# A language-model tower on one core: the recurrent layer's step reordered, attention maxima 1.5 pairs ahead, and the routing stage double buffered

## The chip, the core and the metric

The kernel runs on one core of one Trainium2 chip. The core has five engines that take their own instruction streams and meet at semaphores: TensorE (PE, matrix products; PEld is its weight load), VectorE (DVE), ScalarE (ACT), GpSimd (POOL) and SyncE (SP), which issues most transfers. The metric is the device time of one launch in microseconds (us), the median of the runs.

## The reference

Eight sequences of 1024 tokens, 128 channels wide, pass through an embedding, a recurrent layer (RWKV: a decayed running softmax over time, then a gated feed-forward part), an adder on nibbles that changes only a few channels, attention that feeds its own output back in, and a mixture of 64 experts with a shared one. Every stage is added to what enters it, and every stage sees the layer norm of that. The core of each:

```python
h = _layernorm(x, ln1_g, ln1_b)
xk = h * att_mix_k + hh * (1 - att_mix_k)
...
rwkv = sr * _wkv(time_decay, time_first, k, v)
x = x + jnp.einsum('btc,dc->btd', rwkv, Wo)
...
kk = jnp.square(jax.nn.relu(kk))
kv = jnp.einsum('bth,ch->btc', kk, Fv)
rkv = jax.nn.sigmoid(jnp.einsum('btc,dc->btd', fr, Fr)) * kv
...
scores = jnp.einsum('bhtd,bhsd->bhts', q, k) * D ** (-0.5)
attn = jax.nn.softmax(scores, axis=-1)
...
gate = (entropy < ENTROPY_THRESHOLD).astype(x.dtype)
deeper = _fractal(out, w_qkv, b_qkv, depth + 1)
return out + gate * deeper
...
return attn_out @ w_out + b_out
...
logits = xf @ gate_w.T
scores = jax.nn.sigmoid(logits.astype(jnp.float32))
top_scores, top_idx = jax.lax.top_k(scores, K)
buf = jnp.zeros((E, CAP, d), dtype=xf.dtype).at[flat_e, pos].set(x_pairs, mode='drop')
...
shared = jax.nn.silu(xf @ sw1) * (xf @ sw3) @ sw2
```

## The kernel before

The launch is a row of stages. Their times in the profiled execution are in the table of the next section. Work is in float32, except for attention's scores, which are made of operands split into bf16 parts. A "wide" tile is one sequence: 128 partitions x 1024 elements. The numbers behind L are lines of the kernel before.

**Recurrent layer** (`stage_rwkv`). A software pipeline of calls `step(f, b, e)` over the eight sequences: f is the sequence in its front part (embedding norm, projections, the running softmax), b the one in its back part (the feed-forward part), e the one whose result gets attention's input norm. Two calls fill it, a loop runs five, three drain it. The same `step` is written for each engine, and the order of the calls in it is the order on that engine. On VectorE it was: `front_norm` (L297), `end_attention`(e) (L386), `back_norm`, `front_args`, `back_mix` (L362 and L364, the mix fk of the back part), `front_wkv` (the scans: the one of L315 waits for ScalarE's copy ks of the keys, L448; the result y is L346), `back_gate` (L371: the product of the gate gateB with the value product; it waits for `kv_done`), `emb_stats`(f+1), `front_out` (L352, x2), `back_nibble`(b) (L378, statistics of the result). TensorE makes, for the back part, four hidden blocks (L490, weights w_fk), then gateB's projection, then, after the last of ScalarE's `squared_relu`, all four value matmuls (weights w_fv) into psum tile B0, and raises `kv_done`. GpSimd gathers the next embeddings and makes the powers (L204 to L219) that turn a variance into a reciprocal deviation; a wait named `rstd_ready` joins them to VectorE and ScalarE. The embedding's needs two powers in sequence, since its output is normalised twice. ScalarE does the normalisations (L435, L445, L454), the exponentials, the gates' sigmoids and the squared relu.

**Attention** (`stage_attention`). Five levels are written; the entropy gate lets two run here. A level has 32 pairs ("slots" s: sequence b, and two of its eight heads), each of 16 steps i. In each step TensorE makes one transposed score tile (L1352) that ScalarE exponentiates (L1241), the products with the values (L1359), and, for a later pair, one "unit" of scores (L1314) that VectorE reduces to maxima (`reduce_unit`, L995: 1.22 us for 128 x 1024). The units of pair s+2 ran in the 16 steps of pair s. When they are all there, `join_groups` and `split_max` (L1002 to L1021) make the pair's maxima, TensorE turns them (the use "m" of the psum tile `misc`), and VectorE copies them (L1026) beside the operands of the scores. `uses_at` tells in which step the tile `misc` serves for what: "m", the projections of a coming sequence ("t0" to "t7", in the table `TM_AT`), the outputs "o0" and "p1". The operands qa and ka of a pair come back from DRAM by transfers that SyncE issues (`load_parts`, L804 and L805): two per pair and half. TensorE's unit 0 and unit 8 wait for them. ScalarE copies the output tile out at steps 0 and 8 (L1225). GpSimd does the split into parts, the values, the squares and the gaps. Before the pairs of a level, a prelude projects the first sequence and makes the units of pairs 0 and 1.

**Routing** (`stage_route`). Steps `step(f, b, r)` over the eight sequences: f in front, b = f-1 in back. TensorE projects attention's output with w_out (`project`: turn a tile, ScalarE's `copy_a`, then `by_token` into psA, L1813), VectorE adds it to the residual (L1634), takes the norm, and multiplies the shared expert's halves (L1658, gT); back: top-2 of the logits, ranks by a product with a triangle of ones, and the place of each token (slot_b, L1732). GpSimd scatters the rows by 16 indirect transfers per sequence (L1614) out of the tiles `rows` (filled by ScalarE, L1786) with the places `slot_b`. It also made H + b_out for the next sequence (`residual`, L1592). There was one pair of `rows` and one `slot_b`, so sequence b's copies waited for the transfers of b-1 (`sent`). The order of the matmuls after gT was: `by_token`(psT, gT) for this sequence, then `turn`(psC) and `project` for the next.

## Time and profile before

| what | us |
|---|---|
| median of 3 runs (3376.95 to 3380.74) | 3380.48 |
| the profiled execution | 3386.61 |
| its span in the profile | 3384.8 |
| recurrent layer, 0 to 543 | 543; VectorE busy 410, TensorE 311, ScalarE 211, GpSimd 208 |
| first prelude of attention, 543 to 619 | 76; VectorE 45, TensorE 53 |
| attention's pairs and second prelude, 619 to 2815 | 2196; TensorE busy 2061, VectorE 1592, ScalarE 1288, GpSimd 757 |
| routing, 2850 to 3145 | 295; VectorE 205, GpSimd 144, TensorE 134 |
| experts, 3145 to 3340 | 195; GpSimd 125, TensorE 104 |
| combining, 3340 to 3385 | 45; DMA engines busy throughout |

A stretch's busy time says which engine fills it. Where none does, as in the recurrent layer and the routing, the end is set by a chain of short works across engines, and the waits of the engine that is busiest show the links. A wait is put down to the engine that came last.

### The profile page before, as it was taken

To read this page: it belongs to the slowest core of one execution; us is meant where nothing else is said; L and a number is where in the kernel's file an instruction comes from. 1 tells how busy PE (TensorE), PEld (TensorE's weight loads), DVE (VectorE), ACT (ScalarE), POOL (GpSimd) and SP (SyncE) were. 2 spreads that over 40 slices of the span, in tenths; PEclk is the share of its full clock that TensorE was granted. 3 is DMA by queue.
4 is the path that set the end of the run, shared out by engine and by line. 5 is a ranking of instruction groups with operands and counts; after the bars stand their busy time and mean duration, and the time that the engine had idled before them with its cause. 6 is when DMAs were issued, how large, how long until landed. Compare 5 with 4: busy or idle time off the path is not lost. (4 is left out here: it accounts for less than half of the span.)

```text
span 3384.8 us, 57908 instructions
## 1 busy us (share of the span) xinstructions
PE 2671.1 (79%) x17373; PEld 1244.5 (37%) x17373; DVE 2341.4 (69%) x4505; ACT 1627.6 (48%) x2841; POOL 1260.7 (37%) x1940
## 2 busy tenths in 40 slices
PE   2767664999999999999779999999999995553461
PEld 1333321344444444444314444444444442332230
DVE  5888855777777777777367777777777762886224
ACT  2535341456565666565516565666656563331110
POOL 4344413324342433343124333333333321455562
PEclk8878785899999999999959999999999997776675
DMA  1500001011010110110010011010110100000436
GB/s 48 187 6 12 6 0 44 20 50 37 30 48 32 37 45 24 47 39 21 3 57 30 30 48 36 33 48 24 45 39 20 52 8 7 23 11 9 109 93 166
DMA packets 138047, 137.40 MB, mean 41 GB/s; under 512 B 39611, under 2 KB 104153, under 8 KB 137728
## 3 DMA queue, kind: packets, MB, share of 16 engines
q1 hardware_dynamic: 127488, 122.28, 11.2%
q0 software_dynamic: 10240, 11.25, 1.2%
q8 instruction: 154, 2.52, 0.3%
q14 instruction: 165, 1.35, 0.1%
HBM read 79.44 MB, written 63.05 MB: 42 GB/s over the span
## 5 line engine op out<-in xcount | busy, mean ns | idle before, releaser
L1241 ACT ACTIVATE s_pt<-s_scoreT 128x512 f32<-128x512 f32 x2048 | 1110.9, 596 | 760.2 <-PE s_scoreT L1352 607.6
L995 DVE TENSOR_REDUCE s_mg<-s_score 128x32 f32<-128x1024 f32 x1024 | 1242.7, 1222 | 263.7 <-PE s_score L1314 233.9
L1359 PE MATMUL s_psV<-s_pt,s_v_aug 128*64 128x512 f32 x4096 | 1070.9, 597 | 1.3 <-ACT s_oT L1225 0.9
L1314 PE MATMUL s_score<-s_ka,s_qa 96*64 96x512 bf16 x4096 | 652.6, 394 | 62.2 <-DMA s_qa<-parts_dram 38.8
L1352 PE MATMUL s_scoreT<-s_qa,s_ka 99*64 99x512 bf16 x4096 | 650.9, 384 | 49.4 <-ACT s_pt L1241 38.2
L1352 PEld LDWEIGHTS s_scoreT<-s_qa,s_ka 99*64 99x64 bf16 x4096 | 239.6, 109 | 601.5 <-ACT s_pt L1241 419.0
L896 POOL TENSOR_TENSOR s_mg<-s_mg,s_mx 128x512 f32<-128x512 f32 x64 | 67.0, 1047 | 1022.4 <-DVE s_mx L1002 1022.4
L1359 PEld LDWEIGHTS s_psV<-s_pt,s_v_aug 128*64 128x64 f32 x4096 | 301.7, 136 | 175.1 <-ACT s_oT L1225 22.3
L1314 PEld LDWEIGHTS s_score<-s_ka,s_qa 96*64 96x64 bf16 x4096 | 247.1, 111 | 278.1 <-DVE s_mg L995 74.5
L1614 POOL DMA_INDIRECT slot_x<-s_rows,s_slot_b x128 | 127.9, 999 | 118.7 <-DVE s_slot_b L1732 79.4
L1927 POOL DMA_INDIRECT pair_y<-s_ye,s_xe x128 | 125.1, 977 | 72.5 <-issue 37.3
L889 POOL TENSOR_TENSOR s_mg<-s_mg 128x256 f32<-128x256 f32 (+4 forms) x320 | 126.1, 394 | 69.7 <-issue 17.9
L861 POOL TENSOR_TENSOR s_parts<-s_qk,s_parts 128x1024 bf16<-128x1024 f32 x32 | 68.0, 2126 | 156.1 <-ACT s_parts L1221 156.1
L889 POOL TENSOR_TENSOR s_sq<-s_sq 128x256 f32<-128x256 f32 (+3 forms) x256 | 109.7, 429 | 38.1 <-issue 2.6
L1982 DVE TENSOR_TENSOR s_gT<-s_sg,s_psH 128x256 f32<-128x256 f32 x32 | 13.5, 421 | 155.3 <-ACT s_sg L1972 155.3
L1295 PE MATMUL s_misc<-s_w_tm,s_xT 128*64 128x384 f32 x512 | 113.0, 523 | 6.3 <-DVE s_qkv L1030 4.7
L994 DVE TENSOR_REDUCE s_all_low<-s_score 128x1 f32<-128x32 f32 x64 | 12.2, 191 | 150.0 <-PE s_score L1314 150.0
L1030 DVE TENSOR_TENSOR s_qkv<-s_misc,s_b_tm 128x384 f32<-128x384 f32 x128 | 71.1, 555 | 64.6 <-PE s_misc L1295 64.3
L1370 PEld LDWEIGHTS s_misc<-ident,s_oT 128*64 128x64 f32 x2048 | 86.0, 140 | 77.0 <-issue 77.0
L1941 PE MATMUL s_psX<-ident,s_xe 128*128 128x128 f32 x128 | 27.4, 353 | 100.4 <-DMA s_w<-in_w 100.4
L490 PE MATMUL s_psB<-s_fk,s_w_fk 128*128 128x512 f32 x128 | 75.7, 743 | 39.0 <-DVE s_fk L364 22.6
L485 PE MATMUL s_psF<-ident,s_den 128*128 128x128 f32 x64 | 15.7, 427 | 102.8 <-DVE s_den L297 102.8
(267 smaller groups left out, 3353.6 us busy)
## 6 DMA issues: line engine op xcount, KB each, us to landing
parts_dram<-s_parts SPq DMA_DIRECT2D x32, 768.0 KB, 3.3
s_ka<-parts_dram SPq DMA_DIRECT2D x128, 96.0 KB
s_qa<-parts_dram SPq DMA_DIRECT2D x128, 96.0 KB
slot_x<-s_empty SPq DMA_DIRECT2D x16, 516.0 KB, 7.0
s_xe<-slot_x SPq DMA_DIRECT2D x32, 258.0 KB, 2.8
pair_y<-s_empty SPq DMA_DIRECT2D x16, 512.0 KB, 7.0
s_ka<-parts_dram SPq DMA_DIRECT2D x128, 64.0 KB
s_qa<-parts_dram SPq DMA_DIRECT2D x128, 64.0 KB
```

The source lines that it names most:

```text
L490: last = pe.matmul(dst[:, bass.ts(h, HALF)], w, src[:, bass.ts(h, HALF)], start=start, stop=stop)
L889: pool.tensor_tensor(tile[:, :, 0:width], tile[:, :, 0:width], tile[:, :, width:2 * width], ALU.add)
L995: dve.tensor_reduce(mg[s % 2][:, i, :], score[:, i % 2, :, :].rearrange("p b n -> p (b n)").rearrange("p (g n) -> p g n", g=GROUPS), AX.X, ...
L1030: dve.tensor_tensor(qkv[:, j, :], misc[:, 0:3 * D], b_tm[:, :], ALU.add).then_inc(misc_free, 1)
L1241: act.activation(pt[:, h, i % 2, :], scoreT[:, h, :], ACT.Exp, scale=SCALE).then_inc(exp_done, 1)
L1295: last = pe.matmul(misc[c * TILE:(c + 1) * TILE, 0:3 * D], xT[:, bass.ts(2 * j + c, TILE)], w_tm[:, :], start=True, stop=True)
L1314: last = pe.matmul(score[c * TILE:(c + 1) * TILE, i % 2, half, :], qa[r][0:KROWS, h, bass.ts(2 * t + c, TILE)], ka[r][0:KROWS, h, bass.ts( ...
L1352: last = pe.matmul(scoreT[c * TILE:(c + 1) * TILE, h, :], ka[p][:, h, bass.ts(2 * t + c, TILE)], qa[p][:, h, bass.ts(th, HALF)], start=Tru ...
L1359: last = pe.matmul(psV[h * VW:(h + 1) * VW, :], v_aug[p][:, t, h, :], pt[:, h, i % 2, :], start=(t == 0), stop=(t == TPB - 1))
L1370: last = pe.matmul(misc[c * TILE:(c + 1) * TILE, j * 2 * OW:(j + 1) * 2 * OW], oT[:, th, bass.ts(2 * j + c, TILE)], used, start=True, stop ...
L1614: pool.indirect_dma_start(out=slot_x, out_offset=bass.IndirectOffsetOnAxis(ap=slot_b[:, k, j:j + 1], axis=0), in_=rows[k][:, j, :], in_off ...
L1927: pool.indirect_dma_start(out=pair_y, out_offset=bass.IndirectOffsetOnAxis(ap=xe[r][:, u, D:ROW].bitcast(I32), axis=0), in_=ye[r][:, u, :] ...
```

## The change

**Recurrent layer.** The two powers for the embedding become one instruction on 16 columns, the second variance being worked out on VectorE in one more small instruction. `back_nibble` moves from the end of a step to the next step, behind `front_norm`, and `end_attention` to behind `back_norm`; `emb_stats` now stands ahead of `back_gate`. TensorE's four value matmuls go into psum tile F1, and the first three are made between the hidden blocks and around the gate's projection, so that one is left after the last squared relu. For that ScalarE makes the front's gate and the copy of the values ahead of all four squared relus. The end sequence's normalisation of X_tok on ScalarE goes behind hB. GpSimd makes the nibble norm's power and the sum emb + x2 at the start of a step instead of at its end, and `front_out` waits for that sum.

```diff
-                    pool.tensor_tensor(r[:, :], veps[LN_EMB][:, :], exponent[:, :], ALU.pow)
+                    pool.tensor_tensor(rs_emb[:, :, :].rearrange("p a t -> p (a t)"),
+                                       veps_emb[:, :, :].rearrange("p a t -> p (a t)"), exponent[:, :], ALU.pow)
...
-                    pool.tensor_tensor(v[:, :], v[:, :], exponent[:, :], ALU.pow)
...
                     if e is not None:
-                        end_attention(e)
+                        back_nibble(e)
                     if b is not None:
                         back_norm(b)
+                    if e is not None:
+                        end_attention(e)
...
+                        if emb_next:
+                            emb_stats(f + 1)
                     if b is not None:
                         back_gate(b)
                     if f is not None:
-                        if emb_next:
-                            emb_stats(f + 1)
                         front_out(f)
-                    if b is not None:
-                        back_nibble(b)
...
-                        for j in range(HID // P):
-                            hidden_block(j, b)
+                        hidden_block(0, b)
+                        hidden_block(1, b)
+                        if f is not None:
+                            pe.wait_ge(gate_ready, f + 1)
+                        for j in range(2):
+                            hidden_block(j + 2, b)
+                            value_block(j, b)
                         pe.wait_ge(relu_out, 4 * b + 3)
                         shifted(B1, TO_FR, hB).then_inc(fr_done, 1)
+                        value_block(2, b)
                         pe.wait_ge(relu_out, 4 * b + 4)
-                        for j in range(HID // P):
-                            last = wide(B0, w_fv[:, j, :], hidden[:, j, :], start=(j == 0), stop=(j == HID // P - 1))
-                        last.then_inc(kv_done, 1)
+                        value_block(3, b).then_inc(kv_done, 1)
```

VectorE, the end of the recurrent loop's body and the start of the next step, before (L346 is y, L371 the product with the gate, L352 x2, L378 the nibble sum):

```order
L346 TENSOR_TENSOR s_y<-s_num,s_den 128x1024
L371 TENSOR_TENSOR s_rk<-s_gateB,s_psB 128x1024
L305 ISA
L287 BN_STATS s_stats<-s_emb 128x6 x8
L290 BN_AGGR s_mv<-s_stats 128x2 x8
...
L352 TENSOR_TENSOR ACC<-s_x,s_psF 128x1024
...
L378 ISA
L378 TENSOR_TENSOR H_tok<-ACC,s_psB 128x1024
```

and after (the same y, L371, L352 and L378; L415 is the loop's branch, L295 the next front's norm):

```order
L344 TENSOR_TENSOR s_y<-s_num,s_den 128x1024
L303 ISA
L281 BN_STATS s_stats<-s_emb 128x6 x8
L284 BN_AGGR s_mv<-s_stats 128x2 x8
...
L371 TENSOR_TENSOR s_rk<-s_gateB,s_psF 128x1024
L352 TENSOR_TENSOR ACC<-s_x,s_psF 128x1024
L281 BN_STATS s_stats<-ACC 128x6 x8
...
L290 TENSOR_SCALAR s_veps<-s_mv 128x8
L415 REGISTER_ALU
L415 COMPARE_AND_BRANCH
L295 TENSOR_SCALAR s_den<-s_emb,s_mv,s_rs_emb 128x128 x8
L378 TENSOR_TENSOR H_tok<-ACC,s_psB 128x1024
```

The statistics of the embedding moved ahead of the product with the gate, and the nibble sum moved past the loop's branch, behind the first instructions of the next front.

**Attention.** The units run 1.5 pairs ahead (`AHEAD` = 8 steps and a pair) rather than 2: units 8 to 15 of pair s+1 in steps 0 to 7 of pair s, units 0 to 7 of pair s+2 in steps 8 to 15. The prelude makes 8 units of pair 1, not 16. Joining the maxima moves from step 1 to step 7, their split from step 3 to 8, and what follows them (turn, copy, raising the gaps) likewise; two of the projections' places in `misc` move too. GpSimd's work in a pair starts with the output sum, the staging and the squares, and does gaps, split and room later.

```diff
-TM_AT = {1: {9: 0, 13: 1, 14: 2, 15: 3}, 2: {9: 4, 13: 5}, 3: {4: 6, 6: 7}}
+TM_AT = {1: {9: 0, 11: 1, 13: 2, 15: 3}, 2: {9: 4, 13: 5}, 3: {4: 6, 6: 7}}
+AHEAD = STEPS // 2
...
+    pair, j = (s + 1, i + AHEAD) if i < AHEAD else (s + 2, i - AHEAD)
+    return (pair, j) if pair < SLOTS else None
...
-    if s < SLOTS - 1 and i == 8:
+    if s < SLOTS - 1 and i == 10:
         uses += ["m"]
...
-                        if i == 1 and with_max(s):
-                            join_groups(s + 1)
...
-                        if i == 3 and with_max(s):
+                        if i == AHEAD - 1 and with_max(s):
+                            join_groups(s + 1)
+                        if i == AHEAD and with_max(s):
                             split_max((p + 1) % PAIRS, s + 1)
...
-                    for i in range(STEPS):
+                    for i in range(AHEAD):
                         reduce_unit(1, i, level)
...
-                        if i == 4 and with_max(s):
+                        if i == 12 and with_max(s):
                             raise_gaps(s + 1, level)
```

VectorE at the start of a level's first pair, before (L995 reduces a unit, L1002 joins the maxima, L1014 to L1021 split them):

```order
L995 TENSOR_REDUCE s_mg<-s_score 128x32
L1002 TENSOR_REDUCE s_mx<-s_mg 128x16
L1004 TENSOR_TENSOR s_all_low<-s_all_low,s_mx 128x1
...
L995 TENSOR_REDUCE s_mg<-s_score 128x32
...
L995 TENSOR_REDUCE s_mg<-s_score 128x32
L1014 TENSOR_SCALAR s_mparts<-s_mx 128x16
L1016 SCALAR_TENSOR_TENSOR s_mrest<-s_mx,s_mparts 128x16
L1019 CAST s_mparts<-s_mrest 128x16
L1021 TENSOR_TENSOR s_mparts<-s_mrest,s_mparts 128x16
```

and where the same work stands after, in steps 7 and 8 of that pair (L1003 a unit, L1010 the join, L1022 to L1029 the split, L1002 the first unit's lowest score):

```order
L1003 TENSOR_REDUCE s_mg<-s_score 128x32
L1010 TENSOR_REDUCE s_mx<-s_mg 128x16
L1012 TENSOR_TENSOR s_all_low<-s_all_low,s_mx 128x1
...
L1002 TENSOR_REDUCE s_all_low<-s_score 128x1
L1003 TENSOR_REDUCE s_mg<-s_score 128x32
L1022 TENSOR_SCALAR s_mparts<-s_mx 128x16
L1024 SCALAR_TENSOR_TENSOR s_mrest<-s_mx,s_mparts 128x16
L1027 CAST s_mparts<-s_mrest 128x16
L1029 TENSOR_TENSOR s_mparts<-s_mrest,s_mparts 128x16
```

Between join and split there were two units before (steps 2 and 3), and one unit now, the first of pair s+2 with its extra reduction of L1002; the join itself comes right behind the last unit of its pair.

**Routing.** `rows` and `slot_b` exist twice, each with its own `sent`. GpSimd's sum with b_out is gone: VectorE adds H_tok itself, and TensorE adds b_out into psA with a product of the identity behind each of the eight token tiles. TensorE turns the next sequence's tile (`turn_a`) ahead of `by_token`(psT), so that ScalarE's `copy_a` can run beside it. ScalarE fills `rows` at the start of its step and stages the next tile before the copy xfT.

```diff
-                    by_token(psA, aT, w_out[:, :], D).then_inc(projected, 1)
+                    for j in range(TPB):
+                        pe.matmul(psA[:, bass.ts(j, D)], aT[:, bass.ts(j, P)], w_out[:, :], start=True, stop=False)
+                        last = pe.matmul(psA[:, bass.ts(j, D)], ident[:, :], b_out[:, :], start=False, stop=True)
+                    last.then_inc(projected, 1)
...
                         pe.wait_ge(shared_g, f + 1)
+                        if f < BATCH - 1:
+                            turn_a(f + 1)
                         by_token(psT, gT, w_s2[:, :], D).then_inc(shared_out, 1)
-                        if not (isinstance(f, int) and f == BATCH - 1):
+                        if f < BATCH - 1:
                             project(f + 1)
```

TensorE in a routing step from the ranks to the next projection, before:

```order
L1825 MATMUL s_ps_rank<-s_sel,s_before 128x512
L1826 MATMUL s_ps_rank<-s_cum,s_ones 128x512
L1813 MATMUL s_psT<-s_w_s,s_gT 128x128 x8
L1803 MATMUL s_psC<-ident,s_acs 128x128 x8
L1813 MATMUL s_psA<-s_w_out,s_aT 128x128 x8
```

and after, where the last two rows then come seven more times:

```order
L1823 MATMUL s_ps_rank<-s_sel,s_before 128x512
L1824 MATMUL s_ps_rank<-s_cum,s_ones 128x512
L1796 MATMUL s_psC<-ident,s_acs 128x128 x8
L1806 MATMUL s_psT<-s_w_s,s_gT 128x128 x8
L1816 MATMUL s_psA<-s_w_out,s_aT 128x128
L1817 MATMUL s_psA<-s_b_out,ident 128x128
```

The turn of the next tile (psC) now stands ahead of the shared expert's product (psT), and each token tile of psA has a second product behind it.

## Rows read from the trace of the kernel before

**Rows 1.** Windows view, attention's pairs: window, us, busy us per engine, clock, DMA.
```profile
619.00:2815.00 2196.00, 2060.94 (x15111) 917.37 (x15107) 1592.19 (x2590) 1287.63 (x2391) 756.61 (x1425) 0.97 0.10 34
```

**Rows 2.** VectorE's waits, recurrent layer: waiting line, releaser, us, times, longest.
```profile
DVE s_rk L371 <- PE s_psB L490: 50.4, 8, 21.8
...
DVE s_pp L315 <- ACT s_ks L448: 23.9, 8, 10.8
```

**Rows 3.** VectorE's timeline, one step: start, duration, what, [idle before, releaser].
```profile
289.23 1.22 DVE L371 TENSOR_TENSOR s_rk<-s_gateB,s_psB 128x1024 f32<-128x1024 f32 x1 [5.38 <-PE s_psB L490]
...
301.21 1.11 DVE L297 TENSOR_SCALAR s_den<-s_emb,s_mv,s_rs_ln 128x128 f32<-128x128 f32 x4 [0.30 <-issue]
```

**Rows 4.** Groups of the recurrent layer by line: busy us, mean ns, idle before.
```profile
L490 PE MATMUL s_psB<-ACC,s_w_fv 128*128 128x512 f32 x128 | 56.2, 592 | 0.0
...
L204 POOL TENSOR_TENSOR s_rs<-s_veps,s_exponent 128x8 f32<-128x8 f32 x8 | 13.4, 1675 | 159.6 <-DVE s_veps L293 159.6
```

**Rows 5.** VectorE's timeline in the recurrent layer's first steps and its drain.
```profile
26.70 2.14 DVE L297 TENSOR_SCALAR s_den<-s_emb,s_mv,s_rs_ln 128x128 f32<-128x128 f32 x8 [6.03 <-POOL s_nb L215]
...
88.14 2.29 DVE L315 TENSOR_TENSOR_SCAN s_pp<-s_decay,s_ks 128x1024 f32<-128x1024 f32 x1 [7.17 <-ACT s_ks L448]
...
482.58 1.23 DVE L362 TENSOR_TENSOR s_rk<-s_hB 128x1024 f32<-128x1024 f32 x1 [4.48 <-ACT s_hB L454]
```

**Rows 6.** Waits of TensorE in the attention stage.
```profile
PE s_score L1314 <- DMA s_qa<-parts_dram: 38.8, 16, 5.6
```

**Rows 7.** TensorE's timeline, attention: a wait for a load, one for VectorE.
```profile
2639.16 0.62 PE L1314 MATMUL s_score<-s_ka,s_qa 96*64 96x512 bf16 x4 [1.72 <-DMA s_qa<-parts_dram]
...
2715.98 0.62 PE L1314 MATMUL s_score<-s_ka,s_qa 96*64 96x512 bf16 x4 [1.16 <-DVE s_mg L995]
```

**Rows 8.** ScalarE's timeline, attention: output copies at both ends of periods.
```profile
668.45 0.60 ACT L1225 ACTIVATE s_oT<-s_psV 128x512 f32<-128x512 f32 x1
...
709.07 0.60 ACT L1225 ACTIVATE s_oT<-s_psV 128x512 f32<-128x512 f32 x1
...
2618.96 0.60 ACT L1225 ACTIVATE s_oT<-s_psV 128x512 f32<-128x512 f32 x1
...
2654.97 0.60 ACT L1225 ACTIVATE s_oT<-s_psV 128x512 f32<-128x512 f32 x1
...
2719.24 0.60 ACT L1225 ACTIVATE s_oT<-s_psV 128x512 f32<-128x512 f32 x1 [0.43 <-PE s_psV L1359]
...
2750.00 0.60 ACT L1225 ACTIVATE s_oT<-s_psV 128x512 f32<-128x512 f32 x1 [0.43 <-PE s_psV L1359]
...
2777.17 0.60 ACT L1225 ACTIVATE s_oT<-s_psV 128x512 f32<-128x512 f32 x1
...
2801.35 0.60 ACT L1225 ACTIVATE s_oT<-s_psV 128x512 f32<-128x512 f32 x1
```

**Rows 9.** VectorE's timeline in the prelude of attention's first level.
```profile
599.28 19.05 DVE L995 TENSOR_REDUCE s_mg<-s_score 128x32 f32<-128x1024 f32 x16
```

**Rows 10.** VectorE's timeline in two routing steps: residual, product gT.
```profile
2970.65 1.22 DVE L1634 TENSOR_TENSOR s_h<-s_h,s_psA 128x1024 f32<-128x1024 f32 x1 [2.89 <-PE s_psA L1813]
...
2992.21 1.21 DVE L1658 TENSOR_TENSOR s_gT<-s_sg,s_psA 128x1024 f32<-128x1024 f32 x1
...
3068.08 1.22 DVE L1634 TENSOR_TENSOR s_h<-s_h,s_psA 128x1024 f32<-128x1024 f32 x1 [3.72 <-PE s_psA L1813]
...
3086.73 1.21 DVE L1658 TENSOR_TENSOR s_gT<-s_sg,s_psA 128x1024 f32<-128x1024 f32 x1
```

**Rows 11.** TensorE's timeline in the first of these routing steps.
```profile
2994.77 3.78 PE L1813 MATMUL s_psT<-s_w_s,s_gT 128*128 128x128 f32 x16 [1.80 <-DVE s_gT L1660]
...
3001.37 2.05 PE L1813 MATMUL s_psA<-s_w_out,s_aT 128*128 128x128 f32 x16 [1.11 <-ACT s_aT L1761]
```

**Rows 12.** GpSimd's timeline in the routing: its residual sum, and a late scatter.
```profile
2987.75 2.37 POOL L1592 TENSOR_TENSOR s_h<-H_tok,s_b_out 128x1024 f32<-128x1024 f32 x1
...
3118.20 0.99 POOL L1614 DMA_INDIRECT slot_x<-s_rows,s_slot_b  x1 [2.72 <-ACT s_rows L1786]
```

187 lines of the change are left out of this document (86 added, 101 removed).

## The prediction, made before the result was known

> **What bounds the kernel now.** I read the table of stretches first: 2196 of 3385 us lie in the attention's pairs, where TensorE is busy 2061 us and at 0.97 of its full clock [rows 1]. There only what makes TensorE wait, or what it need not do, counts. In the recurrent layer and the routing no engine is busy throughout, so a chain across engines sets the end; there I read the waits of VectorE, the engine busiest in both, and in each stage one step of its timeline. In the recurrent layer VectorE waits 50.4 us for the value product (L371) and 23.9 us for the copy of the keys (L315) [rows 2]. In attention TensorE waits 38.8 us for operands coming back from DRAM [rows 6]. In the routing one pass leads from the residual sum to gT on VectorE and from gT to the next psA on TensorE [rows 10, 11]. The experts and the combining stage are not touched.
>
> The profiled execution took 3386.6 us, 6.1 more than the median of 3380.5. All sums are made against it, and the result is scaled by 3380.5/3386.6 = 0.998.
>
> **Recurrent layer: -43.**
> *The value product.* Of the 50.4 us at L371 the longest, 21.8, is in the drain, so 28.6 lie in seven steps, 4.1 each. Two things move ahead of that wait. The statistics of the embedding: the 11.98 us from L371 to the next front [rows 3] hold three sums of 1.22, three sets of statistics and 0.30 of idle time, so 2.7 a set. And the value matmuls: 56.2 us for eight sequences is 7.0 each [rows 4], of which three quarters, 5.3, now stand before the last squared relu. 8.0 is more than 4.1, and more than the 5.4 of the step shown, so I let all 28.6 go. If TensorE gets no earlier, since it waits for the same squared relus, only the statistics count: at most 2.5 x 7 = 17.5, and 11 stay.
> *The copy of the keys.* 10.8 of the 23.9 us are in the first step [rows 2] and 7.2 in the second [rows 5]; neither has a sequence in e, so `back_nibble` adds nothing there. The other 5.9 us, in six steps, meet a `back_nibble` of 2.7 + 1.2 = 3.9 us that now stands between: they go.
> *The new wait.* `end_attention` needs GpSimd's power of statistics that come only one `back_norm` earlier, where it had a whole front before. A power takes 1.675 us [rows 4], with two small ones about 2.5 us, against 2.14 us for eight normalising instructions like those of L297 [rows 5]: 0.25 a step, +1.5 in six. VectorE's `back_norm` is the cover; without it the wait would cost up to 2.5 x 6 = 15. Queued behind this wait stand `front_args` and all of the running softmax.
> *The drain.* The 4.5 us at L362 for hB [rows 5] go, as the X_tok normalisation leaves its way and `back_nibble` fills it; the interleaved value matmuls and the power made early are worth 0 to 5.3 more. I take 6.6 in all, near the row.
> *The start.* The 6.0 us wait for the embedding's two powers [rows 5] shrinks. One 16-column power is 1.675 us if columns cost nothing and 3.35 if they cost all; four small instructions go. I take 3.3 over the first two steps, bounds 0 and 6.
> Sum: -28.6 - 5.9 + 1.5 - 6.6 - 3.3 = -43.
>
> **Attention: -62.**
> *Waits for operands.* TensorE waits at the first unit of a pair that uses operands of the sequence just projected: 16 waits, 38.8 us, two of them in the preludes and 5.6 long each [rows 6]. The other 14, 27.7 us, come once a sequence; the last of them took 1.72 [rows 7]. Units that start 8 steps later leave their load 15 us more, and the longest wait is 5.6. The full price is read from the periods in which they fall. The last is 2654.97 - 2618.96 = 36.01 us [rows 8], or 34.29 without its wait; the fourteen sum to 518.7, the first being 40.62 [rows 8], and 518.7 - 14 x 34.29 = 38.6. So 10.9 us lie beside the waits themselves, in pairs whose TensorE had just stood still. I take 38.6; the lower end is 0, if half a pair does not free them.
> *Waits for VectorE.* In the first pair of a sequence join and split sit among units, and TensorE waits for the maxima: 14 such waits of 0.6 to 1.16 us [rows 7], 10.7 together. With join and split in steps 7 and 8, away from the projections, I let them go: -10.7.
> *The prelude.* 16 units there run at VectorE's pace, 19.05/16 = 1.19 us each [rows 9]. Eight fewer save 9.5 a level, 19 in two. They are made up in the last pairs, which had none: a pair with units takes 2750.00 - 2719.24 = 30.76, one without 2801.35 - 2777.17 = 24.18 [rows 8], so a unit costs 0.41 there and eight cost 3.3 a level. -19.1 + 6.6 = -12.5.
> The later join, turn, copy and raising of the gaps I cost at nothing: from split to the end of the pair are seven steps of some 1.9 us, and the maxima are wanted only in the next pair. Uncovered, they are the slower rival below.
>
> **Routing: -6.**
> *GpSimd's residual sum goes.* In a step where it (2.37 us [rows 12]) lies beside VectorE's back part, residual sum to gT takes 2992.21 - 2970.65 = 21.56 us; in one where it does not, 3086.73 - 3068.08 = 18.65 [rows 10]. 2.9 in five steps: -14.5. The end on the other side is 0, if the difference is chance.
> The Trainium skill, "SBUF — State Buffer", "Who interferes with whom", says that VectorE and GpSimd share one pair of ports under an exclusive lock; by that a lock held for the whole 2.37 us would make it at most 11.9, 2.6 less than the rows give.
> *The bias on TensorE.* After gT, TensorE made 16 passes for psT (3.78 us, 0.236 each), 8 for psC, waited 1.11 for the copy, and made 16 for psA (2.05, 0.128 each) [rows 11]: 8.65 here, 8.2 on the average of the steps. The two prices stand near 2 to 1, as the two levels of its clock do; the engine had idled before psT and worked on psT and psC before psA. Now 8 + 16 + 32 = 56 passes follow one another, the copy hidden by psT. If 16 to 24 of them run at the slow price as before, that is 16 x 0.236 + 40 x 0.128 = 8.9 to 24 x 0.236 + 32 x 0.128 = 9.8, taken 9.4. +1.2 x 7 = +8.8 with rounding. All slow it would be 56 x 0.236 = 13.2.
> *The first projection* has 16 more passes and no cover: 2.05 to 3.78, +2.8.
> *Two sets of rows and places.* Only the last steps wait for them: 2.72 us at GpSimd [rows 12] and some 0.4 before: -3.1. Elsewhere another wait ends later.
> Sum -14.5 + 8.8 + 2.8 - 3.1 = -6.
>
> **The sum.** -43 - 62 - 6 = -111: 3275.6 for the profiled execution, 3270 for the median.
>
> **The rivals.**
> *Split maxima delay TensorE in every pair.* The join comes directly behind a pair's last unit, then one unit with an extra reduction, then the split: the burst that cost up to 1.16 us in 14 pairs [rows 7] now comes in all 62. For it: less slack between join and split. Against it: only one sequence in four pairs showed it when projections stood beside it. At 0.6 us it is 62 x 0.6 = 37: 3307.
> *The value wait stays in part* (+11, above): 3281.
> *The bias passes run at the slow price* since the turn comes first and the work is broken there: 3.8 x 7 = +27: 3297.
> *Half a pair does not free the loads*, so the change does not do what it says (+38.6): 3308.
> *Slower.* The same burst, but with the path join, split, turn, copy late for its users, so that the next pair's scores wait for it. It decides from 111/62 = 1.8 us in each of 62 pairs, over one and a half times the longest wait of that kind [rows 7]; then the time is above 3380.
> *More gain:* the start at its full 6 us, the drain at its upper end and nothing given back in the last pairs: 18 less, 3252.
>
> **How the numbers follow.** Chances: the forecast 0.62, with 3255 to 3290 as its own range; maxima in every pair 0.11; value wait in part 0.07; slow bias passes 0.08; loads not freed 0.05; slower rival 0.05, of which 0.01 ends near no change; more gain 0.02. The range, 3252 to 3312, reaches to the first four rivals and leaves out the slower one and the tails. About 0.2% is what a measurement of this kernel can tell from no change: faster by more than that 0.95, within it 0.01, slower 0.04.
>
> **What the profile after would show.** Recurrent layer 500 us long, with L371's waits nearly only in the drain and the L315 waits only in the first two steps. Attention's pairs 2.7% shorter, with no waits of units for operands outside the preludes, 9.5 us less of prelude. Routing's step some 1.7 us shorter before gT and 1.2 longer behind it. The forecast is wrong if TensorE waits for VectorE in every pair, if the scores wait for the maxima, or if GpSimd or ScalarE turns up as the releaser in the recurrent step, which then keeps its length.

## The result, and the profile after

| | us | against the kernel before |
|---|---|---|
| before, median (4 runs, 3376.95 to 3382.91) | 3380.61 | |
| after, median (4 runs, 3409.72 to 3421.38) | 3412.17 | ratio 1.0099, 95% interval 1.0078 to 1.0121 |
| forecast | 3270, range 3252 to 3312 | 0.967 |

The change made the kernel 1% slower, where 3.3% faster was forecast. Spans of the profiled executions: 3384.8 before, 3419.6 after; the latter is the slowest of its four runs (3421.38), 9 us above the median. The two traces cut at the same events (TensorE's first output of attention as ScalarE copies it, the first and the last output copy of the pairs, TensorE's first turn of the routing, the residual sums of sequences 0 and 7, the experts' first turn) give:

| stretch | before | after | difference | forecast |
|---|---|---|---|---|
| recurrent layer, up to attention's first copy | 544.66 | 511.55 | -33.1 | -43 |
| first prelude and half a pair, up to the first output copy | 90.74 | 81.19 | -9.6 | |
| the pairs and the second prelude | 2177.29 | 2258.36 | +81.1 | |
| attention together | 2268.03 | 2339.55 | +71.5 | -62 |
| between attention and routing | 30.31 | 32.46 | +2.2 | 0 |
| routing, up to the experts' first turn | 302.43 | 297.26 | -5.2 | -6 |
| experts and combining | 239.37 | 238.78 | -0.6 | 0 |

The other stretches moved the way that was forecast, the recurrent layer by 10 us less. Attention ended 133 us from its forecast, on the other side. The windows view over the whole attention stage, before and then after (window, its us, busy us of PE, PEld, DVE, ACT and POOL with their counts, granted clock, DMA share, GB/s):

```profile
544.66:2812.69 2268.03, 2111.88 (x15282) 928.29 (x15282) 1636.35 (x2636) 1294.07 (x2403) 778.38 (x1454) 0.96 0.10 35
511.55:2851.10 2339.55, 2136.37 (x15282) 902.46 (x15282) 1735.53 (x2636) 1294.41 (x2403) 779.35 (x1454) 0.95 0.10 34
```

VectorE is busy 1736 us where it was 1636: 99 more for the same 2636 instructions. TensorE's waits in the same stage after the change, answering to [rows 6] (engine, line, releaser: us in total, times, longest):

```profile
PE s_misc L1329 <- DVE s_qkv L1038: 82.4, 28, 3.0
...
PE s_score L1322 <- DVE s_mg L1003: 13.6, 33, 1.0
PE s_score L1322 <- DMA s_qa<-parts_dram: 11.2, 2, 5.6
```

The waits for operands are gone but for the two in the preludes, as forecast. A new one stands in their place: 28 times, twice in each of seven sequences and in both levels, TensorE waits 2.7 to 3.0 us at L1329, the turn m of the maxima, for VectorE's bias sum L1038. VectorE's and GpSimd's timelines at the first of them (start, duration, what, idle before) show where it comes from:

```profile
627.33 1.22 DVE L1003 TENSOR_REDUCE s_mg<-s_score 128x32 f32<-128x1024 f32 x1
628.63 1.99 DVE L1022 TENSOR_SCALAR s_mparts<-s_mx 128x16 bf16<-128x16 f32 x1
630.70 0.18 DVE L1024 SCALAR_TENSOR_TENSOR s_mrest<-s_mx,s_mparts 128x16 f32<-128x16 f32 x1
630.95 1.95 DVE L1027 CAST s_mparts<-s_mrest 128x16 bf16<-128x16 f32 x1
632.97 0.18 DVE L1029 TENSOR_TENSOR s_mparts<-s_mrest,s_mparts 128x16 bf16<-128x16 f32 x1
633.32 1.22 DVE L1003 TENSOR_REDUCE s_mg<-s_score 128x32 f32<-128x1024 f32 x1 [0.17 <-issue]
634.46 0.55 DVE L1038 TENSOR_TENSOR s_qkv<-s_misc,s_b_tm 128x384 f32<-128x384 f32 x1
```

```profile
627.07 1.05 POOL L903 TENSOR_TENSOR s_mg<-s_mg,s_mx 128x512 f32<-128x512 f32 x1 [10.72 <-DVE s_mx L1010]
...
628.47 2.13 POOL L868 TENSOR_TENSOR s_parts<-s_qk,s_parts 128x1024 bf16<-128x1024 f32 x1
630.74 2.13 POOL L870 TENSOR_TENSOR s_qk<-s_qk,s_parts 128x1024 f32<-128x1024 f32 x1
633.01 2.13 POOL L872 TENSOR_TENSOR s_parts<-s_qk,s_parts 128x1024 bf16<-128x1024 f32 x1
```

Two instructions on 16 columns take 1.99 and 1.95 us. Each starts just after one of GpSimd's three subtractions of `split` and ends with it (628.47 + 2.13 = 630.60; 630.74 + 2.13 = 632.87). The two between them, L1024 and L1029, start 0.04 us ahead of a subtraction and take 0.18. The trace has the same in all 28 places: L1022 and L1027 end within 0.04 us of the end of the subtraction that they meet. Step 8 of pairs 4b+1 and 4b+2 is where GpSimd splits the projected operands, and it is the step into which `split_max` was moved. Behind it on VectorE stands the bias sum of t0 (t4 in pair 4b+2), and the turn m in step 10 needs the psum tile `misc` that this sum frees. TensorE's timeline there, and windows of the whole core (columns as above; the last window is the half pair from an output copy to the next at another of the 28 places):

```profile
635.15 0.22 PE L1329 MATMUL s_misc<-ident_bf,s_mparts 128*48 128x128 bf16 x1 [2.68 <-DVE s_qkv L1038]
```

```profile
632.50:635.20 2.70, 0.05 (x1) 0.08 (x1) 2.46 (x5) 0.00 (x0) 2.49 (x2) 1.00 0.00 0
637.00:639.00 2.00, 2.00 (x8) 0.64 (x6) 0.59 (x2) 0.31 (x1) 1.18 (x2) 0.50 0.04 6
908.51:929.66 21.15, 17.86 (x131) 7.49 (x129) 18.57 (x27) 10.20 (x19) 10.10 (x12) 1.00 0.15 51
```

Behind the first standstill TensorE works at a granted clock of 0.50, the lower of its two levels. This does not happen every time: of the 28 halves with a wait, 17 show a mean granted clock below full (0.85 to 0.93) and 11 show 1.00, as the half from 908.51 does, whose wait is 2.96 us. Worked out from these means, the 17 hold 89 us at the lower level, which costs 44 us more than full speed would. ScalarE copies outputs in steps 8 and 0. The halves from step 8 of pairs 4b+1 and 4b+2 to step 0 of the next pair hold the new waits and show the whole price (they answer to [rows 8]):

```profile
625.79 0.60 ACT L1233 ACTIVATE s_oT<-s_psV 128x512 f32<-128x512 f32 x1
648.63 0.60 ACT L1233 ACTIVATE s_oT<-s_psV 128x512 f32<-128x512 f32 x1
664.83 0.60 ACT L1233 ACTIVATE s_oT<-s_psV 128x512 f32<-128x512 f32 x1
686.90 0.60 ACT L1233 ACTIVATE s_oT<-s_psV 128x512 f32<-128x512 f32 x1
```

and before:

```profile
686.35 0.60 ACT L1225 ACTIVATE s_oT<-s_psV 128x512 f32<-128x512 f32 x1
...
726.33 0.60 ACT L1225 ACTIVATE s_oT<-s_psV 128x512 f32<-128x512 f32 x1
```

648.63 - 625.79 = 22.84 us and 686.90 - 664.83 = 22.07; before, such halves took 686.35 - 668.45 = 17.90 and 726.33 - 709.07 = 17.26 [rows 8]. The sixteen of the first kind in both levels add up to 338.95 us (281.45 before), those of the second kind to 340.61 (266.85): +57.5 and +73.8, +131 in 28 places, 4.7 each on the mean: 3.3 where the clock stays full, 4.8 to 6.3 where it falls. The waits of 82.4 us and the 44 of the clock are 127 of the 131. The halves between, from step 0 to step 8 of pairs 4b+2, which held the waits for operands before, went from 291.57 to 255.73: -35.8. Two of these sixteen lie in the last sequences, had no such wait, and grew by 2.7 us each with the units that are now made up there; the other fourteen lost 41.3.

### The profile page after: what moved, and what is told of

The parts are those of the page before. It is cut to its first block and busy times, and to the rows that moved or that the text cites. A ratio compares the mean times of both kernels' runs of the same rounds, so it can differ in the third digit from the quotient of the medians.

```text
span 3419.6 us, 58055 instructions
## 1 busy us (share of the span) xinstructions
PE 2706.1 (79%) x17501; PEld 1239.3 (36%) x17501; DVE 2430.9 (71%) x4513; ACT 1628.0 (48%) x2841; POOL 1239.5 (36%) x1892
## 5 line engine op out<-in xcount | busy, mean ns | idle before, releaser
L1003 DVE TENSOR_REDUCE s_mg<-s_score 128x32 f32<-128x1024 f32 x1024 | 1243.4, 1222 | 367.9 <-PE s_score L1322 338.0
L1360 PEld LDWEIGHTS s_scoreT<-s_qa,s_ka 99*64 99x64 bf16 x4096 | 231.2, 110 | 610.9 <-ACT s_pt L1249 485.4
L1367 PEld LDWEIGHTS s_psV<-s_pt,s_v_aug 128*64 128x64 f32 x4096 | 293.3, 138 | 191.6 <-ACT s_oT L1233 21.8
L1322 PEld LDWEIGHTS s_score<-s_ka,s_qa 96*64 96x64 bf16 x4096 | 239.0, 112 | 241.3 <-DVE s_mg L1003 50.8
L879 POOL TENSOR_TENSOR ACC<-ACC,X_tok 128x256 f32<-128x256 f32 x64 | 46.5, 726 | 492.0 <-DVE X_tok L1052 492.0
L903 POOL TENSOR_TENSOR s_mg<-s_mg,s_mx 128x512 f32<-128x512 f32 x64 | 67.1, 1048 | 431.1 <-DVE s_mx L1010 431.1
L887 POOL COPY s_v_aug<-s_qkv 128x256 f32<-128x256 f32 x64 | 25.6, 400 | 283.3 <-DVE s_qkv L1038 161.5
L1038 DVE TENSOR_TENSOR s_qkv<-s_misc,s_b_tm 128x384 f32<-128x384 f32 x128 | 71.1, 555 | 74.0 <-PE s_misc L1303 73.8
L212 POOL TENSOR_TENSOR s_rs<-s_veps,s_exponent 128x8 f32<-128x8 f32 x24 | 52.5, 2186 | 130.7 <-DVE s_veps L290 130.7
```

The source lines that it names most:

```text
L1003: dve.tensor_reduce(mg[s % 2][:, i, :], score[:, i % 2, :, :].rearrange("p b n -> p (b n)").rearrange("p (g n) -> p g n", g=GROUPS), AX.X, ...
L1038: dve.tensor_tensor(qkv[:, j, :], misc[:, 0:3 * D], b_tm[:, :], ALU.add).then_inc(misc_free, 1)
L1322: last = pe.matmul(score[c * TILE:(c + 1) * TILE, i % 2, half, :], qa[r][0:KROWS, h, bass.ts(2 * t + c, TILE)], ka[r][0:KROWS, h, bass.ts( ...
L1360: last = pe.matmul(scoreT[c * TILE:(c + 1) * TILE, h, :], ka[p][:, h, bass.ts(2 * t + c, TILE)], qa[p][:, h, bass.ts(th, HALF)], start=Tru ...
L1367: last = pe.matmul(psV[h * VW:(h + 1) * VW, :], v_aug[p][:, t, h, :], pt[:, h, i % 2, :], start=(t == 0), stop=(t == TPB - 1))
```

## The experiments

The theory: GpSimd's split holds up VectorE's split of the maxima by some 3.6 us, the bias sum queued behind it is late, the turn m waits for the tile that this sum frees, and TensorE then runs slowly. The rivals: the later join leaves too little slack by itself; or the loss lies in what the stages do to one another. Unless said otherwise the ratios are to the kernel before, run beside them on the same chip (3382 to 3383 us).

**One stage at a time.** `att_only` has attention changed and the rest as before; `att_before` has the reverse (no diff: the functions of the one kernel in the other).

> The attention stage as changed; recurrent layer and routing as before. Theory 1 (all of the loss is in attention): from the two traces attention's prelude and pairs take 81 us more in the pairs and 9.7 less in the first prelude, so 3380.6 + 72 = about 3452. Rival (the stages disturb one another, for instance a later start of the pairs shifts transfers): the sum of this run's and the next one's differences from the kernel before misses +31.6 by more than 6 us.

> Recurrent layer and routing as changed; attention as before. Theory 1: -33 in the recurrent layer and -5 in the routing, so 3380.6 - 38 = about 3342, faster than both kernels. Rival: above 3350, if part of these gains rests on the changed attention.

Measured: 3457.5 us, ratio 1.0225 (1.0207 to 1.0242), and 3332.9 us, ratio 0.985 (0.983 to 0.9869). +75.3 and -49.3 add up to +26 where both together gave +31.6: within the 6 us, but not by much. All of the loss is in attention. The gain of `att_before` is 11 us larger than expected, and that is for the most part not the change's: its pairs, with the code of before, took 2169.0 us in its profiled execution against 2177.3. The waits for operands account for 3.6 of these 8.3 us (35.2 us in 16, where 38.8 in 16 stood in [rows 6]); the rest stays open.

**GpSimd's split moved out of the way** (`split_late`):

```diff
-                    if start is not None:
-                        split(level * PROJECTIONS + (start // 2 + 1))
                     if with_max(s):
                         room_of(s + 1, level)
+                    if start is not None:
+                        split(level * PROJECTIONS + (start // 2 + 1))
```

> The changed kernel, but GpSimd makes the split of the projected operands behind the room of the next pair (around step 13) instead of right after the gaps (step 8). Theory 1: VectorE's split of the maxima is held up 3.6 us by GpSimd's split in step 8, the bias sum of t0 or t4 stands behind it on VectorE, the turn m waits for the psum tile that this sum frees, and TensorE, having stood 3 us, comes back at a lower granted clock; with the collision gone the 28 waits of 82.4 us go, and the first halves of pairs 4b+1 and 4b+2 return from 20.5 to 23.6 us to 17.9 and 17.3: 57 + 74 = 131 less, about 3281. Theory 2 (a join at step 7 and a turn at step 10 leave too little slack anyway): the waits stay near 80 us, the time above 3390. Theory 3 (the waits go, but the loads then come late since the split does): waits of units for operands of 5 us in 14 places, about 3350.

Measured: 3283.2 us, ratio 0.9715 (0.9695 to 0.9734). Of 131 us, 129 came back, by moving two lines on an engine that is a third busy. VectorE's split in this kernel, at the place shown above, and GpSimd's first subtraction:

```profile
627.18 0.17 DVE L1022 TENSOR_SCALAR s_mparts<-s_mx 128x16 bf16<-128x16 f32 x1
627.43 0.17 DVE L1024 SCALAR_TENSOR_TENSOR s_mrest<-s_mx,s_mparts 128x16 f32<-128x16 f32 x1
627.68 0.17 DVE L1027 CAST s_mparts<-s_mrest 128x16 bf16<-128x16 f32 x1
627.93 0.17 DVE L1029 TENSOR_TENSOR s_mparts<-s_mrest,s_mparts 128x16 bf16<-128x16 f32 x1
```

```profile
636.46 2.14 POOL L868 TENSOR_TENSOR s_parts<-s_qk,s_parts 128x1024 bf16<-128x1024 f32 x1
```

and TensorE's waits in its attention stage:

```profile
PE s_score L1322 <- DMA s_qa<-parts_dram: 11.4, 2, 5.8
PE s_misc L1329 <- DVE s_mparts L1029: 9.1, 2, 4.6
```

The split of the maxima ends at 628.10 instead of 633.15 us; 1.45 of this is the earlier first output copy (591.29 instead of 592.74), the other 3.6 are the collision. The turn waits nowhere but in the two preludes, and the loads, which now start later, are still in time. In none of the pairs does the mean granted clock of a half fall below full any more. Theories 2 and 3 fall. The join at step 7, the turn at step 10 and units 1.5 pairs ahead are sound.

**The queue behind it** (`t_at_8`): the collision stays, the bias sums of t0 and t4 go ahead of it.

```diff
-TM_AT = {1: {9: 0, 11: 1, 13: 2, 15: 3}, 2: {9: 4, 13: 5}, 3: {4: 6, 6: 7}}
+TM_AT = {1: {8: 0, 11: 1, 13: 2, 15: 3}, 2: {8: 4, 13: 5}, 3: {4: 6, 6: 7}}
```

> The changed kernel, but the projections t0 and t4 are in step 8 instead of 9, so that their bias sum stands ahead of the split of the maxima on VectorE. The collision with GpSimd stays. Theory 1: VectorE's split still takes some 4 us, but TensorE no longer waits for the bias sum; what stays is what VectorE owes in reduced units, 0.5 to 1.5 us in 28 places, 14 to 42 us, with or without a fall of the clock: 3295 to 3330. Theory 2 (VectorE's lateness itself is what TensorE waits for): the waits only change their name, 70 us or more of them, above 3390.

Measured: 3368.6 us, ratio 0.995 (0.9934 to 0.9966): 44 less than the changed kernel (which ran beside other runs of the kernel before, so such differences carry some 2 us), where 82 to 117 were expected, a miss. The wait did change its name in part:

```profile
PE s_misc L1329 <- DVE s_mparts L1029: 58.5, 30, 4.6
...
PE s_score L1322 <- DVE s_mg L1003: 26.7, 62, 1.0
```

Two of the thirty, 9.1 us, are the preludes'; the 28 in the pairs are some 1.8 us each.

I had overlooked that the turn reads the split maxima themselves. The halves with the new waits sum to 317.06 and 319.97 us. Against `split_late` (282.95 and 268.89) 85 us of loss stay and against the changed kernel 43 are gone: a third of the loss was the bias sum's place in the queue, two thirds are there as soon as the split itself is late.

**Which forms are held up** (`forms`): the same values by other instructions, GpSimd's split left where it is.

```diff
-                    dve.tensor_scalar(mparts[:, 0, :], mx[:, r, :], -1.0, None, ALU.mult)
+                    dve.scalar_tensor_tensor(out=mparts[:, 0, :], in0=mx[:, r, :], scalar=-2.0, in1=mx[:, r, :],
+                                             op0=ALU.mult, op1=ALU.add)
...
-                    dve.tensor_copy(mparts[:, 1, :], mrest[:, :])
+                    dve.tensor_reduce(mparts[:, 1, :], mrest[:, :].rearrange("p (t o) -> p t o", o=1), AX.X, ALU.max)
```

> The changed kernel with two of the four small instructions of split_max in another form, same values: L1022 is a scalar_tensor_tensor of the maxima with themselves (-2 m + m) instead of a tensor_scalar, L1027 a tensor_reduce over an axis of one element instead of a copy. GpSimd's split stays in step 8 beside them. In the changed kernel's trace these two took 1.99 and 1.95 us where GpSimd's subtractions ran, 0.24 and 0.19 elsewhere. Theory 1 (a lock on shared ports, taken for whole instructions; by the Trainium skill, "SBUF — State Buffer", "Who interferes with whom", tensor_scalar and cast take the pair, two SBUF inputs take its read side, tensor_reduce never does): L1022 still takes about 2 us in 28 pairs, L1027 falls to 0.2 and the wait of the turn from 2.9 to about 1.1 us: 28 x 1.8 = 50 less and up to 28 x 1.1 of clock, 3331 to 3362. Theory 2 (GpSimd's traffic slows every small instruction of VectorE alike): both stay near 2 us, time as the changed kernel's, 3412.

Measured: 3413.0 us, ratio 1.0089 (1.0066 to 1.0112): no gain, so the expected time was missed. The timeline of VectorE and of GpSimd at the first place tells why:

```profile
627.29 2.00 DVE L1022 SCALAR_TENSOR_TENSOR s_mparts<-s_mx 128x16 bf16<-128x16 f32 x1
629.36 0.17 DVE L1025 SCALAR_TENSOR_TENSOR s_mrest<-s_mx,s_mparts 128x16 f32<-128x16 f32 x1
629.61 0.17 DVE L1028 TENSOR_REDUCE s_mparts<-s_mrest 128x16 bf16<-128x16 f32 x1
629.85 1.71 DVE L1030 TENSOR_TENSOR s_mparts<-s_mrest,s_mparts 128x16 bf16<-128x16 f32 x1
```

```profile
627.12 2.13 POOL L868 TENSOR_TENSOR s_parts<-s_qk,s_parts 128x1024 bf16<-128x1024 f32 x1
629.40 2.13 POOL L870 TENSOR_TENSOR s_qk<-s_qk,s_parts 128x1024 f32<-128x1024 f32 x1
```

The reduction runs in 0.17 us in the middle of GpSimd's second subtraction, here and in all 28 places, so "everything small is slow" falls. The block went on to the next instruction that has two operands in SBUF, the on-chip memory that both engines read (L1030, 1.71 us, up to 629.40 + 2.13 = 631.53). The form that a tensor_scalar was turned into, with two operands, waits as the tensor_scalar did. By the Trainium skill, "SBUF — State Buffer", "Who interferes with whom", whoever of VectorE and GpSimd issues first holds the shared ports for a whole instruction, against a tensor_scalar, a cast or two operands in SBUF, and never against a reduction. The traces agree: tensor_scalar (1.99) and cast (1.95) in the changed kernel's, the two forms with two operands (2.00 and 1.71) and the reduction (0.17) in this one.

**GpSimd's order of before** (`pool_order`): gaps first, output sum last, otherwise the changed kernel. The body of GpSimd's pair is that of the kernel before; the core of it:

```diff
+                    if with_max(s):
+                        gaps(s + 1, level)
                     if p == 0:
...
-                    if s > 0:
-                        add_output((s - 1) % PAIRS, (s - 1) // PAIRS, use(level, s, "p1") + 1)
```

> The changed kernel with GpSimd's order within a pair as in the kernel before: gaps first, then values, squares, room, staging, split and the output sum. With the join in step 7 the gaps wait there, and all that follows comes later; the split lies behind the room, past step 12. Theory 1 (the loss is the meeting of GpSimd's split with VectorE's split of the maxima, however it is avoided): no waits of the turn, about split_late's 3283. Rival (values and squares behind the gaps come too late for their users): waits for the values or at the join of the keys, some us in each of 14 to 62 pairs, 3300 to 3400.

Measured: 3296.0 us, ratio 0.9741 (0.9719 to 0.9763). The split lies late here too, and the loss is gone but for 13 us against `split_late`; so theory 1 holds in the main, but not its "no waits": the profile has 28 waits of the turn for the bias sum of 12.3 us in all, 0.4 each, where `split_late` has none. In this order GpSimd's squares meet VectorE's split of the maxima: in some 28 pairs three of its four instructions take 0.50 to 0.57 us. They are the pairs with these waits: the same meeting with shorter partners (0.61 us and less). So what matters is less the one order or the other than where the split falls; the new order with a late split is the better one.

**The recurrent layer.** `xtok_late` moves the e sequence's normalisation of X_tok on ScalarE behind the exponentials:

```diff
-                    if e is not None:
-                        act.wait_ge(rstd_ready[LN_ATT], e + 1)
-                        normalize(LN_ATT, lambda j: X_tok[:, e * TPB + j, :], lambda j: H_tok[:, e * TPB + j, :])
                     if f is not None:
                         for k, buf in enumerate((e1b, e2b, ratio)):
...
                         act.activation(vs[:, :], F0[:, :], ACT.Copy).then_inc(kv_copied, 1)
+                    if e is not None:
+                        act.wait_ge(rstd_ready[LN_ATT], e + 1)
+                        normalize(LN_ATT, lambda j: X_tok[:, e * TPB + j, :], lambda j: H_tok[:, e * TPB + j, :])
```

> The changed kernel, but ScalarE normalises X_tok behind the exponentials, the gate and the copy of the values, not ahead of the exponentials. In the trace after the change VectorE waits 1.6 us in six steps for the exponentials (9.6 in all), which stand behind a normalisation of 3.2 us that itself waits for GpSimd's power. Theory 1: these six waits go and nothing takes their place: 9 to 10 less than the changed kernel, about 3402. Rival: the 3.2 us now stand ahead of the squared relus, the hidden blocks and the value product follow later, and the wait at the product with the gate, which has 1.0 us to spare, comes back with 2.2 us in seven steps: 10 less and 13 to 15 more, about 3416.

> The two mends together: GpSimd's split behind the room of the next pair, and X_tok's normalisation behind the exponentials. They lie in different stages, so the sum should hold: split_late's 3283 plus what xtok_late gives against the changed kernel: 3273 by theory 1 of xtok_late, 3287 by its rival. Either is faster than both kernels.

Measured: 3406.5 us, ratio 1.0065 (1.0048 to 1.0082), and with both mends 3282.1, ratio 0.9708 (0.9691 to 0.9724). In the traces the recurrent layer went from 511.55 to 506.29 us. VectorE's waits there, in the changed kernel:

```profile
DVE s_rk L371 <- PE s_psF L485: 22.2, 2, 20.4
DVE s_pp L313 <- ACT s_ks L448: 15.8, 2, 10.7
DVE s_bb L328 <- ACT s_e2b L459: 9.6, 6, 1.6
...
DVE ACC L352 <- PE s_psF L532: 1.7, 2, 1.1
```

and in `xtok_late`:

```profile
DVE s_rk L371 <- PE s_psF L485: 22.9, 2, 20.2
DVE s_pp L313 <- ACT s_ks L448: 16.4, 2, 11.2
DVE ACC L352 <- PE s_psF L532: 4.8, 7, 1.3
```

The 9.6 us of waits for the exponentials went, 3.1 came back at L352 and not at L371, where the rival had put it, and the layer was 5.3 us shorter: between the two expectations. The 5.3 rest on the traces; the ratios' intervals of this kernel and the changed one overlap. Both mends together have the lowest median of all kernels here; that they beat `split_late` alone (3283.2) rests on the trace too (recurrent layer 506.1 us for 511.2), as the medians' ranges overlap.

**The interleaved value matmuls** (`values_last`):

```diff
                         for j in range(2):
                             hidden_block(j + 2, b)
-                            value_block(j, b)
...
-                        value_block(2, b)
                         pe.wait_ge(relu_out, 4 * b + 4)
+                        for j in range(3):
+                            value_block(j, b)
                         value_block(3, b).then_inc(kv_done, 1)
```

> The changed kernel, but the first three value matmul blocks stand together after the gate's projection, ahead of the last squared relu's wait, so nothing is interleaved with the hidden blocks. It prices the interleaving. Theory 1 (as predicted, the interleaving takes up to 5.3 us of matmuls out of the wait of L371): TensorE worked without a break from 258.2 to 272.2 in the step shown, so blocks moved within this stretch cost only where a hidden block then waits for a squared relu: 0 to 3.5 us later, 1.0 of it hidden, in seven steps: 0 to 18 more, with waits at L371 back. Rival (TensorE is bound by the squared relus, the statistics alone hide the wait): within 3 us of the changed kernel.

As the diff shows, the three blocks stand behind the wait for the last squared relu, not ahead of it: all four value products are where they were before the change, so this run undoes the whole of that part of it but the psum tile F1. Measured: 3416.7 us, ratio 1.0103 (1.0086 to 1.0119), which by itself can't be told from the changed kernel's 1.0099; the trace can. The recurrent layer took 517.44 us instead of 511.55, +5.9, in the lower part of theory 1's 0 to 18, where the rival allowed 3. But theory 1's mechanism missed, since the wait at L371 did not come back in the steps:

```profile
DVE s_rk L371 <- PE s_psF L485: 24.2, 2, 21.6
```

Both are near the drain, 2.0 us longer than in the changed kernel; another 3.1 us came at L352.

**The bias passes** (`no_bias`), b_out left out:

```diff
-                        pe.matmul(psA[:, bass.ts(j, D)], aT[:, bass.ts(j, P)], w_out[:, :], start=True, stop=False)
-                        last = pe.matmul(psA[:, bass.ts(j, D)], ident[:, :], b_out[:, :], start=False, stop=True)
+                        last = pe.matmul(psA[:, bass.ts(j, D)], aT[:, bass.ts(j, P)], w_out[:, :], start=True, stop=True)
```

> The changed kernel without the eight products that add b_out in each projection of the routing; b_out is left out of the result, and nothing stands in its place. It prices the bias passes: by the prediction 16 passes of 0.128 us in seven steps and 1.9 to 3.8 in the first, 16 to 18 us less than the changed kernel if all of them lie on the path: about 3395. If TensorE's clock makes the 16 at the slow price it is 7 x 3.8 + 3.8 = 30 less, about 3382. Rival: they lie beside other work, under 5 us.

Measured: 3398.1 us, ratio 1.0048 (1.0032 to 1.0065): 14 less than the changed kernel by the medians, 17 by the ratios. From the first to the last residual sum it took 191.7 us. Nine profiled executions with the changed kernel's routing took 202.95 to 210.84 there, so the passes cost 11 to 19 in seven steps, in which 7 x 2.05 = 14.4 lies, plus about 2 in the first projection. They lie on the path, at about the fast price: 7 x 3.8 = 26.6 for the slow one is outside.

## Why the prediction was wrong, point by point

**The step that failed** is the last one of the attention part: "The later join, turn, copy and raising of the gaps I cost at nothing". They cost 131 us. I had asked whether the maxima are in time for the next pair, and they are. I had not laid the moved instructions beside what the other engines do in step 8 of pairs 4b+1 and 4b+2. GpSimd's timeline of the kernel before has it: three subtractions, 6.7 us in a row, right behind ScalarE's copy of the parts in step 8 of such a pair (its output copy is at 668.45 in [rows 8]):

```profile
669.90 2.13 POOL L861 TENSOR_TENSOR s_parts<-s_qk,s_parts 128x1024 bf16<-128x1024 f32 x1 [4.30 <-ACT s_parts L1221]
672.17 2.13 POOL L863 TENSOR_TENSOR s_qk<-s_qk,s_parts 128x1024 f32<-128x1024 f32 x1
674.45 2.13 POOL L865 TENSOR_TENSOR s_parts<-s_qk,s_parts 128x1024 bf16<-128x1024 f32 x1
```

The change itself then ties the two together. In its order of GpSimd's work the gaps stand ahead of the split, and they wait for the join of the maxima (L903 above: 10.72 us of idle time). In all 28 places GpSimd's split starts 1.55 us after the end of the join that VectorE's own split follows too; its input from ScalarE had been ready for 1.1 to 1.4 us. Whether the split alone, without this wait, would have slipped past was not run.

In the order after the change it can be seen that the bias sum of t0 stands behind `split_max` on VectorE, and that the turn m is the next user of `misc`. And I had quoted the very rule on the shared ports, but only for the residual sum that the change removes from GpSimd, not for the small instructions that it moves beside GpSimd's work.

**The slower rival** was the right direction and nearly the right path (join, split, turn late for its users). Its price was read off the wrong rows: 1.16 us of burst in [rows 7] in every pair, with 1.8 us in each of 62 pairs as the point from which it decides. It was 4.7 us in 28 pairs, 131 in all, against the 111 that the rest was to be worth and the 99 that it was. TensorE waited in the same pair, for the tile that the bias sum holds, and not in the next pair's scores. The chance of 0.05 was far too low for a mechanism whose price I had not bounded by GpSimd's rows.

**The other terms of attention.** Half a pair frees the waits for operands: 41.3 us in the fourteen halves that held them, 38.6 forecast. The prelude: 9.6 us less in the first level and 9.2 in the second, 9.5 a level forecast; some 2 a level were given back in the last pairs, 3.3 forecast. The waits for VectorE missed: -10.7 was forecast. The fourteen waits of 0.6 to 1.2 us did go, and the halves that held them lost 12.9 us. But fourteen new waits for VectorE, of 0.3 to 0.5 us, stand half a pair earlier, in the second half of each sequence's last pair, and these halves take 16.26 us instead of 15.44: +10.8. About 2 us of the term were left. The misses nearly cancel: with the collision gone (`split_late`) the stage takes 80.08 + 2129.69 = 2209.8 us, 58.3 less than before, where 62 was forecast. That the sum is this near is in part luck.

**The recurrent layer**, -33.1 for -43. L371's waits in the steps fell from 28.6 us to 22.2 - 20.4 = 1.8, as forecast, but not for the reason given: in `values_last`, where all four value products stand behind the last squared relu again, they stay away. So the other moves hide them without the interleaving, and the rival's "11 stay" was wrong as well: the layer grew by 5.9, 3.1 of it at another line. The statistics are one such move; but VectorE also comes to L371 some 2.3 us later in each of six steps, by the new wait and the slower L323 named below. The share of each no run shows. The copy of the keys lost 23.9 - 15.8 = 8.1, where 5.9 was forecast, the 2.1 more being in the second step; the wait at L362 is gone; the drain's long wait at L371 only shrank from 21.8 to 20.4. What was missing is a new wait, 9.6 us for the exponentials, behind X_tok's normalisation, which waits for GpSimd's power; and 4.1 us in L323, a tensor_scalar that took 0.69 us before and takes 1.20 on the mean of eight now: in six steps it meets a GpSimd copy (L233) and takes 1.37. The start came as forecast, 3.1 us for 3.3: its two waits of 6.0 and 1.3 us became one of 4.2. One power on 16 columns costs nearly two on 8, and the second wait is gone.

```profile
L205 POOL TENSOR_TENSOR s_rs_emb<-s_veps_emb,s_exponent 128x16 f32<-128x16 f32 x8 | 23.5, 2942 | 118.2 <-DVE s_veps_emb L290 118.2
L323 DVE TENSOR_SCALAR s_ratio<-s_ratio 128x1024 f32<-128x1024 f32 x8 | 9.6, 1199 | 0.6
```

These are groups of the recurrent layer after, with busy us and mean ns; the power took 1675 ns on 8 columns [rows 4]. `values_last` prices the interleaving at 5.9 us.

**The routing**, -5.2 for -6. In the steps shown [rows 10, 11] are answered by VectorE's timeline

```profile
2920.30 1.22 DVE L1629 TENSOR_TENSOR s_h<-H_tok,s_psA 128x1024 f32<-128x1024 f32 x1 [2.44 <-PE s_psA L1817]
...
2939.31 1.21 DVE L1654 TENSOR_TENSOR s_gT<-s_sg,s_psA 128x1024 f32<-128x1024 f32 x1
...
2950.98 1.22 DVE L1629 TENSOR_TENSOR s_h<-H_tok,s_psA 128x1024 f32<-128x1024 f32 x1 [2.47 <-PE s_psA L1817]
```

and by TensorE's

```profile
2941.87 1.97 PE L1796 MATMUL s_psC<-ident,s_acs 128*128 128x128 f32 x8 [1.81 <-DVE s_gT L1656]
2943.63 3.62 PE L1806 MATMUL s_psT<-s_w_s,s_gT 128*128 128x128 f32 x16
...
2950.55 0.39 PE L1817 MATMUL s_psA<-s_b_out,ident 128*128 128x128 f32 x2
```

Residual sum to gT: 19.0 us (18.65 forecast, up to 21.56 before). The 56 passes: 2941.87 to 2950.94 = 9.1 us (9.4 forecast), with the slow price for psC and psT and the fast one behind. First projection: 9.96 - 6.99 = +3.0 (2.8 forecast). The rival of slow bias passes falls. Over all steps, residual sum to gT lost 13.3 us (14.5 forecast), gT to the next residual sum gained 6.1 (8.8 forecast), and what lies behind the last residual sum lost 0.9, where the two sets of rows and places were to save 3.1. The nearness of -5.2 to -6 is partly the trace's: from the first to the last residual sum it takes 210.84 us, the longest of the nine executions with this routing. In `split_late` it takes 206.11, and there one of the early steps makes psC in 1.09 us and psT in 1.95, the fast price for all 56 passes.

## What to carry to other kernels

When a change moves an instruction, lay its new place beside the timelines of all engines, above all GpSimd's beside VectorE's, and not only beside its own deadline: four instructions of 0.17 us each cost 131 us because two of them landed behind the start of a subtraction of 2.13. Ask, too, what sets the other engine's work off: here the same join released both. Follow what is queued behind it to the shared tile that some other engine waits for, and price TensorE's standstill with the slow stretch that may follow it (4.7 us for 2.9 on the mean). A mended order is cheap to try: the two moved lines of `split_late` turned 1% slower into 3% faster.

## What the runs showed of the hardware that I had not expected

- A tensor_scalar, a cast and two-operand forms of VectorE on 16 columns, started 0.16 to 0.46 us after a GpSimd subtraction, end with it: 1.99, 1.95, 2.00 and 1.71 us where they take 0.17 elsewhere. Started 0.04 us ahead of it, they take 0.18. A tensor_reduce in the same place took 0.17.
- Around a standstill of 2.7 to 3.0 us TensorE's granted clock fell to its lower level in 17 halves of 28 and not in the other 11, and a loss of 82.4 us in waits became 131 in time.
- A power on 16 columns took GpSimd 2.94 us, on 8 columns 1.67.
